# Router logits moved from a stage of their own on TensorE into the linear attention loop on VectorE

## The edit

The router's logits are computed per tile inside the linear attention loop: VectorE multiplies the tile's rows by the eight columns of Wg (kept as rows in all partitions, in room that held wv) and sums each product, after the step middle. Each tile's rows are stored to HBM from inside the loop. In route, the transposes, products and copies for the logits go; two constant tables are loaded there, not during the first attention. The list tables come in chunks of 4 columns with 4 buffers, before 8 columns with 2 buffers.

```diff
 def linear_attention_and_gate(nc, io, mem, sem):
+        gate_rows = wv[:].rearrange("p k n -> p (k n)").rearrange("p (e d) -> p e d", d=D)
+        gated_x = wd
 ...
         def _(sp):
+            sp.wait_ge(S["ready"], 8)
+            sp.dma_start(gate_rows, io.gate_rows).then_inc(S["gate_in"], 16)
+            def store(c):
+                sp.wait_ge(S["x_ready"], c + 1)
+                rows = io.x_rows.rearrange("(t p) d -> p t d", p=P)
+                sp.dma_start(rows[:, ds(c, 1), :], mem.xs[:, ds(c, 1), :]).then_inc(S["x_stored"], 16)
+            run_rounds(sp, store, TILES)
+            sp.wait_ge(S["x_stored"], 16 * TILES)
 ...
         def _(dve):
+            def logits(c):
+                dve.wait_ge(S["x_ready"], c + 1)
+                wait(dve, S["logit_ready"], c)
+                xs = mem.xs[:, ds(c, 1), :].to_broadcast([P, NE, D])
+                v.tensor_tensor(gated_x[:], xs, gate_rows, ALU.mult).then_inc(S["logit_part"], 1)
+                dve.wait_ge(S["logit_part"], c + 1)
+                v.reduce_sum(mem.gate[:, ds(c, 1), :].rearrange("p o e -> p (o e)"), gated_x[:], AX.X).then_inc(S["logit_ready"], 1)
 ...
                 finish(c)
                 middle(c + 1)
+                logits(c)
+            dve.wait_ge(S["gate_in"], 16)
+            dve.wait_ge(S["out_scaled"], 7)
             rounds(dve, side_by_side)
             gated(TILES - 1)
             add_net(TILES - 1)
             finish(TILES - 1)
+            logits(TILES - 1)
+            dve.wait_ge(S["logit_ready"], TILES)
 def route(nc, io, mem, moe, sem):
-        CHUNK = 8
+        CHUNK = 4
+        LISTS = 4
 ...
-            for dst, src in ((earlier, io.earlier), (columns, io.columns), (tokens, io.tokens),
+            for dst, src in ((below, io.below), (ones, io.ones), (earlier, io.earlier), (columns, io.columns), (tokens, io.tokens),
                              (spare_rows, io.spare_rows)):
                 sp.dma_start(dst[:], src).then_inc(S["n_in"], 16)
-            sp.dma_start(io.x_rows.rearrange("(t p) d -> p t d", p=P), mem.xs[:]).then_inc(S["x_out"], 16)
 ...
-            for g in range(GROUPS):
-                act.wait_ge(S["xT_ready"], g + 1)
-                wait(act, S["logit_ready"], g - 1)
-                a(xT[:, g % 2], turned[:, g % 2], ACT.Copy).then_inc(S["xT_copied"], 1)
 ...
-                wait(act, S["chunk_used"], i - 1)
+                wait(act, S["chunk_used"], i - LISTS + 1)
 ...
-            for g in range(GROUPS):
-                dve.wait_ge(S["logit_ready"], g + 1)
-                v.tensor_tensor(gate[:, GT * g:GT * g + GT, :], sums[:, g % 2, 0:GT * NE].rearrange("p (t e) -> p t e", e=NE),
-                                bg[:, :].unsqueeze(1).to_broadcast([P, GT, NE]), ALU.add).then_inc(S["logit_out"], 1)
+            v.tensor_tensor(gate[:], gate[:], bg[:, :].unsqueeze(1).to_broadcast([P, TILES, NE]), ALU.add).then_inc(S["logit_out"], 1)
+            dve.wait_ge(S["logit_out"], 1)
+            dve.wait_ge(S["n_in"], 6 * 16)
 ...
-            turn_x(0)
-            for g in range(GROUPS):
-                if g + 1 < GROUPS:
-                    turn_x(g + 1)
-                pe.wait_ge(S["xT_copied"], g + 1)
-                wait(pe, S["logit_out"], g - 1)
-                for t in range(GT):
-                    for k in range(KD):
-                        last = mm(sums[:, g % 2, NE * t:NE * t + NE], xT[:, g % 2, k, P * t:P * t + P], wg[:, k], start=k == 0, stop=k == KD - 1)
-                last.then_inc(S["logit_ready"], 1)
```

More of the change, by code:

```diff
@@ L439, in _ @@
             sp.dma_start(bo[:], io.bo).then_inc(bo_in, 16)
-            routing = ((mem.wg, io.wg), (mem.bg, io.bg), (mem.below, io.below), (mem.ones, io.ones),
-                       (mem.tile_numbers, io.tile_numbers))
+            routing = ((mem.bg, io.bg), (mem.tile_numbers, io.tile_numbers))
             for dst, src in routing:
@@ L881, in _ @@
             second(GROUPS - 1)
+NE, TOP = 8, 2
+MAX_TILES = TOP * TILES + NE
+TOKENS = P * TILES
 def linear_attention_and_gate(nc, io, mem, sem):
@@ L928, in linear_attention_and_gate @@
                  "ms2_ready rs2_ready h2_ready h2T_ready h2T_copied g_ready g_out u_ready gu_ready gu_copied gu_split d_ready d_used "
-                 "var_ready rstd_ready x_ready dve_s pool_held act_held").split()
+                 "var_ready rstd_ready x_ready dve_s pool_held act_held gate_in logit_part logit_ready x_stored").split()
         S = {n: sem(f"d_{n}") for n in names}
@@ L1363, in _ @@
             down(TILES - 1)
-NE, TOP = 8, 2
-MAX_TILES = TOP * TILES + NE
-TOKENS = P * TILES
 def route(nc, io, mem, moe, sem):
@@ L1380, in ps @@
             return ctx.enter_context(nc.psum_tensor(name, shape, F32))
-        wg, bg, below, ones, tile_numbers = mem.wg, mem.bg, mem.below, mem.ones, mem.tile_numbers
+        gate, bg, tile_numbers = mem.gate, mem.bg, mem.tile_numbers
+        below, ones = sb("below", [P, P]), sb("ones", [P, P])
         earlier = sb("earlier", [P, NE, NE])
         columns, tokens, spare_rows = sb("columns", [P, P]), sb("tokens", [P, TILES]), sb("spare_rows", [P, MAX_TILES])
-        xT = sb("r_xT", [P, 2, KD, 512])
-        gate, top, total = sb("r_gate", [P, TILES, NE]), sb("r_top", [P, TILES]), sb("r_total", [P, TILES])
+        top, total = sb("r_top", [P, TILES]), sb("r_total", [P, TILES])
         chosen, match = sb("chosen", [P, TILES, NE]), sb("match", [P, TOP, TILES, NE])
@@ L1395, in route @@
         expert = sb("expert", [P, MAX_TILES])
-        CHUNK = 8
+        CHUNK = 4
         CHUNKS = TOP * TILES // CHUNK
         place, tile_of, column = (sb(n, [P, TOP * TILES]) for n in ("place", "tile_of", "column"))
[L1399 to L1404, removed]
+        LISTS = 4
+        in_column = sb("in_column", [P, LISTS, CHUNK, P], F32R)
+        in_tile = sb("in_tile", [P, LISTS, CHUNK, MAX_TILES])
+        passed = sb("passed", [P, MAX_TILES, NE])
+        numbered = sb("numbered", [P, LISTS, CHUNK, MAX_TILES], F32R)
         fix, second = sb("fix", [P, 2, MAX_TILES]), sb("second", [P, MAX_TILES])
-        turned = ps("r_turned", [P, 2, 2, 512])
         sums = ps("r_sums", [P, 2, 512])
         listed = ps("r_listed", [P, TOP, 128])
-        names = ("n_in xT_ready xT_copied logit_ready logit_out shifted exp_ready "
-                 "counts_ready sums_ready chunk_ready chunk_numbered chunk_used dve_s x_out f_in").split()
+        names = ("n_in logit_out shifted exp_ready "
+                 "counts_ready sums_ready chunk_ready chunk_numbered chunk_used dve_s f_in").split()
         S = {n: sem(f"r_{n}") for n in names}
@@ L1424, in _ @@
             sp.dma_start(mem.bf[:], io.bf).then_inc(S["f_in"], 16)
-            sp.wait_ge(S["x_out"], 16)
             sp.wait_ge(S["f_in"], 32)
@@ L1430, in _ @@
             a = nc.scalar.activation
-            for g in range(GROUPS):
-                act.wait_ge(S["xT_ready"], g + 1)
-                wait(act, S["logit_ready"], g - 1)
-                a(xT[:, g % 2], turned[:, g % 2], ACT.Copy).then_inc(S["xT_copied"], 1)
             act.wait_ge(S["shifted"], 1)
             a(gate[:], gate[:], ACT.Exp).then_inc(S["exp_ready"], 1)
-            act.wait_ge(S["n_in"], 4 * 16)
+            act.wait_ge(S["n_in"], 6 * 16)
             for i in range(CHUNKS):
                 act.wait_ge(S["chunk_ready"], 2 * i + 2)
-                wait(act, S["chunk_used"], i - 1)
+                wait(act, S["chunk_used"], i - LISTS + 1)
                 for n in range(CHUNK):
                     t = (CHUNK * i + n) % TILES
-                    last = a(numbered[:, i % 2, n], in_tile[:, i % 2, n], ACT.Copy, scale=tokens[:, t:t + 1])
+                    last = a(numbered[:, i % LISTS, n], in_tile[:, i % LISTS, n], ACT.Copy, scale=tokens[:, t:t + 1])
                 last.then_inc(S["chunk_numbered"], 1)
@@ L1450, in _ @@
             v = nc.vector
-            for g in range(GROUPS):
-                dve.wait_ge(S["logit_ready"], g + 1)
-                v.tensor_tensor(gate[:, GT * g:GT * g + GT, :], sums[:, g % 2, 0:GT * NE].rearrange("p (t e) -> p t e", e=NE),
-                                bg[:, :].unsqueeze(1).to_broadcast([P, GT, NE]), ALU.add).then_inc(S["logit_out"], 1)
             ch = Chain(dve, S["dve_s"])
-            dve.wait_ge(S["n_in"], 4 * 16)
-            dve.wait_ge(S["logit_out"], GROUPS)
+            v.tensor_tensor(gate[:], gate[:], bg[:, :].unsqueeze(1).to_broadcast([P, TILES, NE]), ALU.add).then_inc(S["logit_out"], 1)
+            dve.wait_ge(S["logit_out"], 1)
+            dve.wait_ge(S["n_in"], 6 * 16)
             ch.link(v.reduce_max(top[:], gate[:], AX.X))
@@ L1508, in _ @@
                 some = slice(CHUNK * i, CHUNK * i + CHUNK)
-                wait(dve, S["chunk_used"], i - 1)
-                v.tensor_tensor(in_column[:, i % 2], columns[:, :].unsqueeze(1).to_broadcast([P, CHUNK, P]),
+                wait(dve, S["chunk_used"], i - LISTS + 1)
```

(38 more changed lines are left out.)

## The program it belongs to

```python
# block 3, per tile of 128 tokens (8 heads of 128)
h = rmsnorm(x, attn_norm_w)
q, k, v = h @ Wq, h @ Wk, h @ Wv
attn = where(causal, q @ k.T, 0)
o = attn @ v + q @ S;   S = S + k.T @ v
x1 = x + rmsnorm(o, out_norm_w) @ Wo
h = rmsnorm(x1, mlp_norm_w)
x1 = x1 + (silu(h @ Wgate) * (h @ Wup)) @ Wdown
x = layernorm(x + x1)
# block 4
gating = softmax(x @ Wg + bg)                 # 8 experts
top_k_indices = argsort(gating)[..., -2:]     # each token goes to two experts
h = silu((x @ W1 + b1) * (x @ W3 + b3))       # of the two experts
mixed = sum(topk_w * (h @ W2 + b2))
x = layernorm(x + mixed @ Wf + bf)
```

## The kernel as it stood

| what | value |
|---|---|
| median of 3 runs | 3713.98 us (3707.38 to 3714.71) |
| the profiled execution, its time | 3713.03 us |
| its span | 3711.2 us |
| TensorE busy over the span | 3382.9 us (91%) |
| TensorE busy from 2400 to 2800 us, inside the loop | 398.64 of 400 us, granted clock 1.00 |
| VectorE busy in the same stretch | 166.04 us |
| last VectorE operation of the loop (rows of the last tile) | starts at 3089.54, 0.41 us |
| TensorE on transposes and logits in route | 3090.28 to 3127.5 us |
| first operation of VectorE on all logits | 3127.84 us |
| chunks of the lists on VectorE: first operation, wait for the last chunk over | 3143.79, 3169.87 us |
| last VectorE operation of route | starts at 3171.15, 0.23 us |
| first matrix product of the experts | 3177.76 us |
| VectorE tensor_tensor, 128x512 f32 | 691 ns |
| VectorE tensor_tensor and reduction, 128x1024 f32 | 1225 and 1221 ns |

### One profiled run, no edit

The page is one execution under the profiler, slowest core; times in us unless marked ns, Lnnn a source line. Parts: engine busy times, 40 slices in busy tenths (PEclk is TensorE's granted clock), DMA queues, the critical chain, the costliest instruction groups (busy, mean ns, idle before and its releaser), DMA issues. The chain is left out here.

```text
span 3711.2 us, 54032 instructions
## 1 busy us (share of the span) xinstructions
PE 3382.9 (91%) x20436; PEld 2184.6 (59%) x20437; DVE 2263.4 (61%) x2737; ACT 1716.7 (46%) x3176; POOL 400.9 (11%) x474
## 2 busy tenths in 40 slices
PE   6699999999999999968884999999999996899985
PEld 3333333333333333325653999999999996566654
DVE  4588888888888888516886344434344442444434
ACT  3267777777777777733231222222232222322223
POOL 1000000000000000011220111111111110343320
PEclk9789999999999999959997999999999996899997
DMA  4601122111111121020000000000000006111123
GB/s 146 147 14 27 27 33 33 27 26 27 27 27 27 30 34 15 1 85 0 0 0 24 1 0 0 0 0 0 0 0 0 0 0 244 34 45 45 45 70 102
DMA packets 68484, 126.23 MB, mean 34 GB/s; under 512 B 12544, under 2 KB 43392, under 8 KB 64896
## 3 DMA queue, kind: packets, MB, share of 16 engines
q1 hardware_dynamic: 61440, 105.58, 12.2%
q0 software_dynamic: 6912, 18.88, 1.7%
HBM read 89.56 MB, written 34.60 MB: 33 GB/s over the span
## 5 line engine op out<-in xcount | busy, mean ns | idle before, releaser
L511 DVE TENSOR_REDUCE top<-search 128x2 f32<-128x1024 f32 x1024 | 1207.3, 1221 | 163.5 <-PE search L550 159.2
L497 ACT ACTIVATE probs<-scoresT 128x512 f32<-128x512 f32 x2048 | 1065.1, 602 | 352.1 <-PE scoresT L561 349.8
L561 PE MATMUL scoresT<-qst,kst 49*128 49x512 f32 x2048 | 760.1, 456 | 27.5 <-ACT probs L497 9.1
L561 PEld LDWEIGHTS scoresT<-qst,kst 49*128 49x128 f32 x2048 | 345.6, 189 | 679.8 <-ACT probs L497 596.3
L550 PE MATMUL search<-kst,qst 48*128 48x512 f32 x2048 | 634.2, 450 | 40.5 <-DMA kst<-k_parts 20.3
L575 PE MATMUL outT<-probs,vstage 128*32 128x512 f32 x4096 | 561.8, 621 | 1.1
L550 PEld LDWEIGHTS search<-kst,qst 48*128 48x128 f32 x2048 | 284.1, 190 | 79.2 <-DVE top L511 36.3
L458 POOL COPY vstage<-values 128x272 f32<-128x272 f32 x32 | 13.6, 426 | 1417.3 <-PE outT L575 1320.2
L1103 DVE COPY attn<-B 128x1024 f32<-128x1024 f32 x32 | 39.2, 1225 | 207.9 <-PE B L1228 207.9
L575 PEld LDWEIGHTS outT<-probs,vstage 128*32 128x32 f32 x4096 | 82.5, 109 | 137.9 <-ACT probs L497 78.7
L1703 PE MATMUL m_first<-e_w,m_xT 128*128 x288 | 137.2, 599 | 0.3 <-issue 0.3
(11 more groups left out here) (284 smaller groups left out, 5270.5 us busy)
## 6 DMA issues: line engine op xcount, KB each, us to landing
kst<-k_parts SPq DMA_DIRECT2D x192, 128.0 KB, 5.0
qst<-q_parts SPq DMA_DIRECT2D x192, 64.0 KB, 4.2
e_w<-in_L_ffn_W SPq DMA_DIRECT2D x3, 4096.0 KB, 28.1
q_parts<-parts SPq DMA_DIRECT2D x16, 512.0 KB, 3.2
k_parts<-parts SPq DMA_DIRECT2D x16, 512.0 KB, 4.8
back<-y_rows SPq DMA_DIRECT2D x16, 512.0 KB, 8.8
xs<-in_L_attn_x SPq DMA_DIRECT2D x2, 2048.0 KB, 13.8
x_rows<-xs SPq DMA_DIRECT2D x1, 4096.0 KB, 14.5
```

Of the source, the lines that this page charges most:

```text
L497: nc.scalar.activation(probs[:, kt % RING, b], bank_of(("keys", s, QB * kt + b))[:], ACT.Exp).then_inc(p_ready, 1)
L511: v.reduce_max(both, bank_of(("search", s, i))[:], AX.X).then_inc(two_used, 1)
L561: nc.tensor.matmul(bank_of(what)[:], kst[HALF * g:HALF * g + STACK + 1, s % RING, P * kt:P * kt + P], qst[HALF * g:HALF * g + STACK + 1, s ...
```

## A guess before measuring

The prediction took the linear attention loop to be bound by TensorE, almost without gaps. Its sum was 3714 + 48 (stall in the loop) - 24 (gain behind it) = 3738 us, range 3715 to 3748.

## Timing with the edit

Change in run time: +0.47%.

The changed kernel took 3729.14 us (median of 5 runs, 3726.01 to 3733.16) against 3713.98 us before in the same session. The ratio is 1.0047, 95% interval 1.0032 to 1.0061: slower, by 12 to 23 us. The profiled execution has a span of 3731.4 us, 20.2 us more than before.

A forecast was written before the change was run, and what follows sets the result against it.

The forecast's parts named there:

- The main cause: Linear attention loop: the multiply with two SBUF operands holds up GpSimd's reciprocal root, so TensorE's transposes wait; 48 us lost.
- The clue: Expert stage, profile before: an operation with two SBUF operands took 1.13 us, not 0.69, ending after GpSimd's addition; reverse expected here.
- The size of the stall: Loop: GpSimd's root starts at about 2968.75 instead of 2967.19, costing TensorE 1.55 us a tile, times 31, 48 us.
- VectorE's time in the loop: Loop: two VectorE operations of about 2.3 us, 4.6 together a tile, fit in 6.35 us idle before the keys.
- Behind the loop: Stretch from the loop to the first expert product: about 24 us gained.
- The step that mattered: Behind the loop: the transfers, not the list tables, set the end first, moving from near 3154 to about 3147.
- The tables: Behind the loop, in route: the list tables would be ready about 34 us earlier.
- this end of the transfers: Behind the loop: transfers stop at about 3147 instead of near 3154.
- the row stores: Transfers behind the loop: dropping the row stores there saves 14.5 us.
- the later start: Transfers behind the loop: they start 5 us later.

## Looking back

### Why the prediction was right

**The main cause.** It was forecast that the multiply of the logits, which reads two operands from SBUF, keeps GpSimd from its one-column operations until it ends, and that this lands on TensorE. That is what happened. Beside the multiply GpSimd's addition took 1.54 us in place of 0.22, TensorE then stood idle 1.36 us once a round, and the loop grew from 1037.4 to 1078.1 us. With the multiply moved behind GpSimd's root, all else the same, the loop was back at 1037.5 us and the kernel took 3691.24 us; with a sum of the same length, one operand from SBUF, in front of the multiply it was 1038.7 us and 3695.05 us, although VectorE worked longer. It is the operands and not the kind of operation: beside another multiply of VectorE in the same round, with one operand from PSUM, GpSimd's root of one column took its usual 0.57 us, and beside half of the multiply with two SBUF operands 1.40 us. The clue stood in the profile before, in another stage and the other way round: VectorE's product of two SBUF operands took 1.13 us in place of 0.69 and ended only after GpSimd's addition had. That VectorE, when it comes first, keeps GpSimd out in the same way was then an inference; these runs show it.

The Trainium skill has this rule: the page SBUF — State Buffer, section Who interferes with whom, says that a VectorE instruction with two SBUF inputs contends with a GpSimd instruction that reads SBUF, and that tensor_reduce on this chip never does. The traces agree on both (1.54 us beside the multiply, 0.22 us beside the sum).

**The size of the stall: 1.55 us a tile forecast, 1.32 measured.** This term of the sum was somewhat too large, 48 us against 40.7. The forecast let the multiply begin when the addition into mid (the sum of the tile's rows and the attention's output) had ended, and paid GpSimd's addition in full, 0.22 us, behind it. In the trace the multiply begins 0.08 us before mid's addition ends (2970.91 against 2970.99), and GpSimd's addition ends only 0.08 us behind the multiply.

**VectorE's time in the loop fits.** Forecast were 4.6 us a tile in 6.35 us of idle time; measured are 2.28 and 2.29 us, with 3.03 us left (the round is 1.3 us longer). Even with a further sum of 2.3 us a tile in front of the multiply the loop was only 1.3 us longer than before the change, over 31 rounds.

**Behind the loop: 24 us gained was forecast, 22.5 measured.** The step that mattered was that the weight transfers, not the list tables, would set the start of the experts. The tables were ready 36 us sooner after the loop (34 forecast), but the last load landed at 3192.7, and the experts' first fetch came at 3193.92, 15 us behind the tables. With the list tables in two buffers of eight columns, as before the change, the tables came 7.9 us later and the experts started at the same distance from the loop, 69.5 us against 69.7.

How the forecast came to this end of the transfers was less sound. It took 14.5 us for the row stores away and added 5 us for the later start, which gives 9.5 us sooner, but wrote 7 without saying where the rest went; measured are 5.9 (59.4 us behind the end of the last rows, 65.3 before). The later start was sized well: the first load was issued 5.1 us behind the rows, 0.3 before. The stores were not: 14.5 us is the time from their issue to landing, but without them, and with two small loads more, the queue's transfers took only 10.7 us less from the first issue to the last landing (54.3 us, 65.0 before). That 24 came close to 22.5 is in part luck.

**The sum.** 40.7 - 22.5 is 18.2 us; the times say 12 to 23. The forecast of 3738 us was 9 us above the median: the stall was 7.3 us too large and the gain 1.5 us, which leaves 5.8, and the remaining 3 us lie between these traces of one execution each (18.2) and the medians (15.2).

### What to carry to other kernels

When work is moved into an engine's idle time, look not only at whether it fits, but at what runs beside it: a VectorE operation with two SBUF operands held GpSimd up until it ended (1.54 us in place of 0.22), and a GpSimd operation of 0.2 us can stand in the chain that feeds TensorE. Such a multiply belongs where GpSimd has nothing urgent; starting it 1.8 us later (2.12 us behind the start of mid, not 0.34) cost nothing here and turned 15 us of loss into 20 us of gain. Cutting it in two helped little, since two GpSimd operations stand in the chain and the second met the second half: 33.4 of the 40.7 us were left.

### What the runs showed of the hardware that was not expected

- GpSimd got in between two VectorE operations that follow one another without a wait. With the multiply in two halves, GpSimd's addition took 0.48 us and the root behind it 1.40 us, where one whole multiply gave 1.54 and 0.57, and neither half took longer for it (1.215 to 1.224 us). The reading that fits is that the way to the operands can change hands where one operation ends, and that whoever comes too late waits for the next end.
- The loop's start wanders by more than its rounds do. In six profiles, one each of the kernel before, the changed kernel and its four variants, the first addition into mid came at 2044.5, 2051.6, 2052.1, 2054.8, 2057.2 and 2057.4 us, while the loop's own length repeated to 0.1 us between kernels with the same stall (1037.4 and 1037.5; 1078.1 and 1078.1). Effects of a few microseconds had to be read from the stretch where they act, not from the total. Why the earlier stages vary was not tested.
